# A four-block transformer stack: fillers on TensorE, blocks that close by semaphores, and expert tiles that begin before the last tokens are sorted

### What is the reference?

```python
x = x + jnp.tanh(g_xattn[0]) * _L0_xattn_ref(_layernorm(x), ctx, ctx, mask, ...)   # 16 heads
x = x + jnp.tanh(g_ffn[0]) * _L0_ffn_ref(_layernorm(x), gate_w, w1, w3, w2)        # 16 experts, top 4
x = x + jnp.tanh(g_xattn[1]) * _L1_xattn_ref(_layernorm(x), ctx, ctx, ...)         # one head
x = x + jnp.tanh(g_ffn[1]) * _L1_ffn_ref(_layernorm(x), ...)                       # two local layers
x = x + jnp.tanh(g_xattn[2]) * _L2_xattn_ref(_layernorm(x), ctx, ...)              # 16 heads
x = x + jnp.tanh(g_ffn[2]) * _L2_ffn_ref(_layernorm(x), ...)                       # 16 experts, top 4, and a shared one
x = x + jnp.tanh(g_xattn[3]) * _L3_xattn_ref(_layernorm(x), ctx, ctx, ...)
x = x + jnp.tanh(g_ffn[3]) * _L3_ffn_ref(_layernorm(x), ...)                       # a filter by Fourier transform
```

```python
probs = jax.nn.softmax(x @ gate_w.T, axis=-1)
topk_w, topk_idx = jax.lax.top_k(probs, 4)
topk_w = topk_w / jnp.sum(topk_w, axis=-1, keepdims=True)
act = jax.nn.silu(jnp.einsum('th,ehi->tei', x, w1)) * jnp.einsum('th,ehi->tei', x, w3)
out = jnp.einsum('teh,te->th', jnp.einsum('tei,eih->teh', act, w2), scores)   # scores: topk_w by expert
```

### Which lines change?

Four things change.

1. Every block is opened with `no_gpsimd_drain=True`: the engines meet at a barrier of semaphores alone, and GpSimd's drain of its descriptor generator is left out.
2. Fillers. Added: 10 before `turn_out` of sequence 15, 7 before each of the ranks of sequences 13, 14 and 15 (L0x and L2x), 8 at the start of L0f_tiles, 7 before `values` of sequences 0 and 1 and 5 before `values` of sequences 14 and 15 of L1x. Taken away: 8 become 3 at the end of L0x and L2x, 50 become none ahead of tile 0, 2 become none at the start of L2f_tiles, 46 become 14 at the end of the tile phases.
3. In L0f_tiles the first 32 tiles (`READY`) are full tiles, of 128 rows from sequences 0 to 11 alone. Their table is worked out in L0x, from the counts after sequence 11: `ready_counts` (12 VectorE instructions), `ready_rows` (8), a transpose pair on TensorE and a copy to integers. SP's first tile load waits for the sends of sequences 0 to 11 only; the other waits stand before tile 32. The zeros are written one expert at a time behind the loads of tiles 6 to 21. The table of the other 47 tiles is worked out by VectorE in seven portions between tiles 1 and 12.
4. Of the 16 late sends eight (sequences 12 and 13) stand ahead of the first output, and eight along the tiles, one behind every third output.

```diff
-        return self.work.enter_context(self.nc.Block())
+        return self.work.enter_context(self.nc.Block(no_gpsimd_drain=True))
...
 # heads_attention, TensorE
             def turn_out(s):
+                if route is not None and s.n == NB - 1:
+                    spin(nc, c, psS[:, 3], 10)
                 pe.wait_ge(s_on, s.n + 1)
...
             def rank(s):
...
                 q, first, size, own = batch(s)
+                if s.n >= NB - 3:
+                    spin(nc, c, psS[:, 3], 7)
                 pe.wait_ge(s_sel, q + 1)
...
+            def ready_table(s):
+                if s.n == LATE - 1:
+                    pe.wait_ge(s_list, READY_LIST)
+                    pe.wait_ge(s_exp, 4 * NB)
+                    for i in range(2):
+                        mm = nc.tensor.transpose(psS[0:1, 0, i * P:(i + 1) * P], r.list[:, 2 + i:3 + i], c.ident)
+                    mm.then_inc(s_listed, 1)
-            each_round([(scores, 0)] + [(logits, -4)] * (route is not None)
+            each_round([(ready_table, -7)] * ready + [(scores, 0)] + [(logits, -4)] * (route is not None)
...
             if route is not None:
-                spin(nc, c, psS[:, 0], 8)
+                spin(nc, c, psS[:, 3], 3)
 # heads_attention, VectorE
-                       + [(soon(places), -5), (late(put_down), -4), (late(places), -4), (late(shares), -4)] * (route is not None),
+                       + [(soon(places), -5), (late(put_down), -4), (late(places), -4)] * (route is not None)
+                       + [(ready_rows, -6), (ready_table, -7)] * ready
+                       + [(late(shares), -4)] * (route is not None) + [(ready_counts, -5)] * ready,
 # single_attention (L1x), TensorE
             def values(s):
+                if s.n < 2:
+                    spin(nc, c, psO[:, 1], 7)
+                if s.n > NB - 3:
+                    pe.wait_ge(s_x, NB)
+                    spin(nc, c, psG, 5)
                 pe.wait_ge(s_pT, s.n + 1)
 # expert_tiles, SP
-            for ring in r.s_sent:
-                sp.wait_ge(ring, 64 * (NB // RING))
-            sp.wait_ge(r.s_empty, 16 * (SPARE + E))
-            sp.wait_ge(s_table, 1)
+            for i, ring in enumerate(r.s_sent):
+                after(sp, ring, 64 * len([n for n in range(LATE if READ else 0) if n % RING == i]))
             for t in range(TILES):
+                if t == READ:
+                    for ring in r.s_sent:
+                        sp.wait_ge(ring, 64 * (NB // RING))
+                    sp.wait_ge(r.s_empty, 16 * (SPARE + E))
+                    sp.wait_ge(s_table, 1)
...
+                if READ and XR <= t < XR + E:
+                    empty(sp, [t - XR])
+                if READ and t == XR + E:
+                    for load in loads:
+                        load(sp)
 # expert_tiles, GpSimd
-            for n in range(LATE, NB):
+            for n in range(LATE, LATE + 2 if READ else NB):
                 send(nc, pool, r, n)
             for t in range(TILES):
...
+                if READ and t % 3 == 2 and t // 12 < NB - LATE - 2:
+                    send(nc, pool, r, LATE + 2 + t // 12, [t // 3 % TOPK])
 # expert_tiles, TensorE
-            spin(nc, c, psT[:, 1], 2 if shared else 0)
+            spin(nc, c, psT[:, 1], 0 if shared else 8)
...
-            if not shared:
-                spin(nc, c, psT[:, 1], 50)
             turn_in(0)
...
+                if READ and t == TABLE_AT:
+                    table(t % 2)
...
-            spin(nc, c, psT[:, 0], 46)
+            spin(nc, c, psT[:, 0], 14)
 # expert_tiles, VectorE, in the loop over the tiles
+                if READ and t == 1:
+                    tile_counts()
+                if READ and t == 3:
+                    tiles_left()
+                if READ and t == 5:
+                    sums()
+                if READ and t == 7:
+                    experts()
+                if READ and t == 8:
+                    tile_rows()
+                if READ and t == 10:
+                    spare_rows()
+                if READ and t == 12:
+                    tile_owners()
```

More of the change, by code:

```diff
@@ L2010, in down @@
                 mm.then_inc(s_d, 1)
-            if not shared:
-                table()
+            if not shared and not READ:
+                table(0)
             for g in range(GROUPS):
@@ L2044, in _ @@
             c.wait(act, weights)
-            if not shared:
-                empty(act, range(E // 2, E))
             for g in range(GROUPS):
```

167 lines of the change are left out of this document (122 added, 45 removed).

### What does the profiler show before the change?

The page is one execution under the profiler, slowest core; times in us unless marked ns, Lnnn a source line. Parts: engine busy times, 40 slices in busy tenths (PEclk is TensorE's granted clock), DMA queues, the critical chain, the costliest instruction groups (busy, mean ns, idle before and its releaser), DMA issues. The chain is left out here.

```text
span 1837.5 us, 38625 instructions
## 1 busy us (share of the span) xinstructions
PE 1710.9 (93%) x12050; PEld 1324.9 (72%) x12094; DVE 1142.0 (62%) x3372; ACT 976.0 (53%) x2775; POOL 921.6 (50%) x1096
## 2 busy tenths in 40 slices
PE   7999589989889999999999999999978999989997
PEld 4787368858646777777777777768857888847775
DVE  4787636627746666766676666457874453327775
ACT  3777235524425656665665666457851455427761
POOL 2366645534445565565556555234774344466610
PEclk9999699999999999999999999999998999999999
DMA  4233355555120000000000000022434344332101
GB/s 158 83 113 104 132 165 172 173 172 188 50 102 1 2 1 1 1 2 1 1 1 1 1 1 1 1 79 90 154 117 171 102 125 131 105 129 91 42 7 47
DMA packets 74550, 138.48 MB, mean 75 GB/s; under 512 B 11568, under 2 KB 56880, under 8 KB 71920
## 3 DMA queue, kind: packets, MB, share of 16 engines
q1 hardware_dynamic: 59472, 95.22, 16.3%
q0 software_dynamic: 13728, 39.60, 6.4%
q10 hardware_dynamic: 1152, 1.18, 0.2%
HBM read 85.14 MB, written 50.82 MB: 74 GB/s over the span
## 5 line engine op out<-in xcount | busy, mean ns | idle before, releaser
L1320 POOL TENSOR_TENSOR L1f_rn<-L1f_ss,L1f_root_c 128x8 f32<-128x8 f32 x64 | 105.9, 1655 | 201.5 <-DVE L1f_ss L1626 200.0
L1453 PE MATMUL L1f_psQ<-L1f_xT,arena 128*128 128x128 f32 x1408 | 167.7, 275 | 0.9 <-ACT L1f_xT L1534 0.9
L1453 PEld LDWEIGHTS L1f_psQ<-L1f_xT,arena 128*128 128x128 f32 x1408 | 164.8, 192 | 2.8 <-ACT L1f_xT L1534 1.1
L1927 POOL DMA_INDIRECT outs_L2f<-L2f_tiles_ys,L2f_tiles_spot x79 | 75.6, 957 | 122.8 <-ACT L2f_tiles_ys L2070 122.8
L1335 POOL TENSOR_TENSOR L1f_rot<-L1f_qn,L1f_sinT 128x512 f32<-128x512 f32 x64 | 113.2, 1790 | 28.8 <-DVE L1f_qn L1642 28.8
L1552 ACT ACTIVATE L1f_sg<-L1f_psQ,vec1f 128x128 f32<-128x128 f32 x192 | 63.4, 364 | 118.7 <-PE L1f_psQ L1453 117.9
L1380 PE MATMUL L1f_psQ<-arena,L1f_hT 128*128 128x512 f32 x256 | 118.4, 605 | 0.6 <-ACT L1f_hT L1541 0.6
L1672 DVE SCALAR_TENSOR_TENSOR L1f_hid<-L1f_psQ,vec1f,L1f_sg 128x128 f32<-128x128 f32 x192 | 61.4, 346 | 78.2 <-ACT L1f_sg L1552 77.1
L1927 POOL DMA_INDIRECT outs_L0f<-L0f_tiles_ys,L0f_tiles_spot x79 | 76.0, 962 | 65.5 <-ACT L0f_tiles_ys L2070 64.9
L1465 PE MATMUL L1f_psB<-arena,L1f_hid 128*128 128x256 f32 (+1 forms) x384 | 99.7, 388 | 0.0
L1325 POOL TENSOR_TENSOR L1f_pr<-L1f_pr,L1f_rs 128x512 f32<-128x512 f32 x64 | 95.7, 1515 | 6.8 <-DVE L1f_rs L1636 6.8
(11 more groups left out here) (512 smaller groups left out, 4700.4 us busy)
## 6 DMA issues: line engine op xcount, KB each, us to landing
L0f_tiles_xs<-rows_L0f SPq DMA_DIRECT2D x79, 144.0 KB, 2.3
L2f_tiles_xs<-rows_L2f SPq DMA_DIRECT2D x79, 144.0 KB, 2.2
arena<-in_w_L2f SPq DMA_DIRECT2D x8, 1120.0 KB
arena<-in_w_L1f SPq DMA_DIRECT2D x8, 1088.0 KB, 7.6
L1x_got<-outs_L0f SPq DMA_DIRECT2D x16, 512.0 KB, 3.7
L3x_got<-outs_L2f SPq DMA_DIRECT2D x16, 512.0 KB, 3.5
arena<-in_w_L0f SPq DMA_DIRECT2D x8, 768.0 KB, 4.9
rows_L2f<-zero SPq DMA_DIRECT2D x31, 144.0 KB
```

What stands on the lines that cost most here:

```text
L1320: nc.gpsimd.tensor_tensor(rn[:, s.p, h], ss[:, s.p, h], root_c[:, 0:LH], ALU.pow).then_inc(s_rn, 1)
L1453: mm = nc.tensor.matmul(out, w, xT[:, k], start=(k == 0), stop=(k == KC - 1), skip_group_check=True)
L1927: nc.gpsimd.indirect_dma_start(r.outs, bass.IndirectOffsetOnAxis(spot[:, t % YR:t % YR + 1], 0), ys[:, t % YR], None).then_inc(r.s_out[t % ...
```

### What were the times without the change?

| | |
|---|---|
| median of three runs | 1834.75 us |
| the profiled execution | 1839.33 us, its span 1837.5 us |
| TensorE (PE) busy | 1710.9 us, 93% of the span |
| VectorE (DVE) busy | 1142.0 us, 62% |
| ScalarE (ACT) busy | 976.0 us, 53% |
| GpSimd (POOL) busy | 921.6 us, 50% |
| mean granted clock of TensorE | 0.979 of full speed |
| L0f_tiles: block released, tile 0, last tile work of TensorE, block ended | 217.2, 245.46, 379.4, 390.9 us |

### What happened to the run time?

Run time went down by 1.4%.

The changed kernel took 1809.99 us (median of four runs, 1809.11 to 1811.97), against 1835.59 us of the kernel before beside it: ratio 0.986, 95% interval 0.9843 to 0.9877. The two profiled executions (1839.33 and 1809.65 us) are 29.7 us apart. The unaltered changed kernel, run again in a later set, had a median of 1811.96 us.

A forecast was written before the change was run, and what follows sets the result against it. TensorE was taken as busy in the tile phases, so gains lie where phases meet: L0f tiles -20.9 (L0x's +1.2 inside), drains -15.6, L1x +1.0, L2x and L2f -1.5, sum -37.0 us; forecast 1798 us, range 1789 to 1811.

The forecast's parts named there:

- Release of L0x, +1.2 us: End of L0x: fillers, `ready_rows` and its copy delay VectorE, release at 218.4 instead of 217.2; bounds -0.5 to +4.
- Start of the tiles, -22.5 us: L0f start: first load 0.9 us behind the release, `hidden` of tile 0 at 223.0, 22.5 us earlier.
- Tiles 0 to 27, no loss beyond 1.5 us: L0f tiles keep their pace, tile 27 at 269.1; VectorE's portions and the zeros cost 1.5 us, bounds 0 and 5.
- GpSimd's count: L0f tiles: 38 indirect DMAs at 1.26 us precede tile 23's output, so `hidden` of tile 27 comes not before 268.8.
- The last rival: Scatter bounds the first 24 L0f tiles if an indirect DMA costs about 2.4 us: 1843 us, chance 0.03.
- The two drains, -15.6 us: Ends of L0f and L2f tiles: without GpSimd's drain the release comes 7.8 us earlier at each.
- L1x, +1.0 us: L1x: added fillers cost time but may win low-clock stretches, net +1.0 us; bounds -5 to +5.3.
- L2x and the start of L2f, -1.5 us: L2x release 0.6 us earlier, and L2f's shared expert starts without its two fillers; bounds -3 to +2.
- The first rival: Fillers and portions cost more: +2.5 us in each tail, L1x at +4 instead of +1; 1806 us, chance 0.22.
- the returning drain: The drain's work moves to GpSimd's next instruction, as in L1x, returning 2 x 7 us: 1812 us, chance 0.07.
- Slower than before: Scatter bounds the first 24 L0f tiles; break-even at 2.2 us per indirect DMA: 1843 us, chance 0.03.

The follow-up runs named there:

- e4: Changed kernel without the fillers it adds in the heads (L0x, L2x) and in L1x: 1803.94 us, ratio 0.9820 to the kernel before.
- e8: Kernel before, without GpSimd's drain and with 14 instead of 46 fillers at the tiles' end: 1819.20 us, ratio 0.9917.
- e1: Changed kernel with the L2x weight load in eight pieces, one behind every fourth tile load from 36 on: 1806.47 us, ratio 0.9842.
- e2: Changed kernel with GpSimd's drain back at every block end: 1828.06 us, ratio 0.9946 to the kernel before.
- e9: Changed kernel with the L2x weight load whole, but issued behind tile load 40 instead of 22: 1807.44 us, ratio 0.9848.
- e6: Changed kernel with eight output buffers instead of four: 1807.88 us, ratio 0.9861 to the kernel before.
- e11: Changed kernel, added fillers out, weight load in eight pieces, eight output buffers, table at tile 20 with transposes in the other PSUM bank: 1800.16 us, ratio 0.9805.
- e3: Kernel before, without GpSimd's drain and nothing else changed (46 fillers kept): 1831.28 us, ratio 0.9967.

### Why the prediction held, and where it failed

- **Release of L0x, +1.2 us.** Right (218.6 for 218.4), with the parts wrong. With fillers out the release is at 215.2 in e4, so they cost 3.4 us and not 1.6, and `ready_rows`, put at 1.8 with its copy, costs nothing visible: e4 has it and its L0x is as long as that of e8, which has not (205.9 and 206.3). The two errors cancelled, which is luck.
- **Start of the tiles, -22.5 us.** `hidden` of tile 0 at 224.44 instead of 223.0. The forecast took 4.6 us from the release; it is 5.2 to 5.8 in the ten traces, 5.8 here, and 0.2 us are the later release. The load's landing and the wait for the rows of tile 1 are longer than before (0.92 us for the latter, 0.35 before); the clock is not what decides (e1, e2).
- **Tiles 0 to 27, no loss beyond 1.5 us.** This is the term that was mis-sized. Forecast 46.1 us and at most these 1.5, measured 56.2, and 53.4 in the second trace. I had taken GpSimd's count as what comes late and left every other buffer its slack. In its place the runs show four things: the weight load that had been hidden in the hole (e1, e9), output landings against four buffers (e6), the table's round trip through PSUM (e11), and low clock behind stalls, 12.5 us of it in this trace against 5.8 in the 46.1 us of before. With all of these taken out, e11 has 267.66 - 221.37 = 46.3 us, and its L0f phase of 143.6 us is that of the prediction (362.2 - 218.4 = 143.8). That the two agree so closely is partly luck: the forecast's 46.1 us hold 5.8 us of low clock, worth 2.9, and e11 has none there. So e11 still loses some 3 us, of which its two longer distances (2.88 at tile 1 and 2.08 at tile 14) are 1.7; the rest stays open.
- **GpSimd's count.** It had GpSimd at work without a break from the first send on. It waited 2.54 us for the output of tile 0 and 0.67 us for each of the next two, where 0.30 is the usual step: 3.0 us that the count left out. It also had `spotted` of tile 27 hold up `hidden` of tile 27, while the trace shows it hold up the one three tiles on. The last rival counts 40 DMAs up to tile 23 where the order has 39, its own output included; that changes nothing.
- **The two drains, -15.6 us.** Right: e2 puts it at 15 to 16 us, and e8 has its two tile phases 7.8 and 8.9 us shorter. That the release would follow needed the 14 fillers, which the text counted and e3 bears out.
- **L1x, +1.0 us.** Measured -1.0, inside the bounds. Two things make it up: 6.8 us less of low clock, -3.4, as in e8, and the added fillers, +2.4 to +2.8 at equal clock (e8 to after). Of the low stretches that the fillers were to win, one of 3.4 us stays in this trace.
- **L2x and the start of L2f, -1.5 us.** L2x -0.7, and 1.1 beyond the drain in L2f: -1.8. The fillers cost about 1.1 us in L2x (190.5 against 189.2 to 189.5).
- **The first rival (fillers and portions cost more, 1806).** 4 us from the result, and right in part in cause: fillers did cost more, 3.4 + 1.1 and 2.4 to 2.8 us in L1x. But 7 to 10 us in the tiles were not in it.
- **The other rivals.** Nearest to the result in time was the returning drain (1812, 2 us away), and yet it is ruled out: the releases follow GpSimd's last wait by 0.2 to 0.3 us, L1x starts no later, and e2 and e8 give the whole price. The time alone would have pointed at the wrong cause. Slower than before needed 2.2 us per indirect DMA; it stayed at 1.26.
- **Why the time is inside the range all the same.** In the profiles the L0f tiles end 10.5 us later than forecast, relative to before. L1x gives 2.0 us back and L3f 1.6, in which nothing was changed and whose length follows the clock; that is luck. The prediction has TensorE at 2.4 GHz outside the stretches of the earlier trace rows, but before there are also 3.4 us of low clock in each of L1f, L3x and L3f, which can come and go by themselves.
- **Carrying the sum from the profile to the median.** The profiled executions are 29.7 us apart, the medians 25.6. The profiled execution of before was 3.7 us above the median of its four runs, 1835.59, and that of after 0.3 below its own. I carried the whole sum over. That low clock makes this difference is likely, not shown: the profiled execution of before had a mean granted clock of 0.979, and among the runs of that kernel in the later sets those with 0.978 and 0.979 are mostly the longer ones, but it has only the one trace.
